# Test-time training with the rate joined to norm weight and target, masks on ScalarE; weight merge and bias adds moved in the second attention

### What is the reference?

```python
def _ln_fused_l2_bwd(x, target, gamma, beta):
    D = x.shape[-1]
    mu = x.mean(-1, keepdims=True)
    std = jnp.sqrt(x.var(-1, keepdims=True) + EPS)
    xh = (x - mu) / std
    gxh = (gamma * xh + beta - target) * gamma
    return (D * gxh - gxh.sum(-1, keepdims=True) - xh * (gxh * xh).sum(-1, keepdims=True)) / (D * std)

def step(carry, x):
    W1_s, b1_s = carry
    xq, xk, xv, eta_mb = x
    Z1 = xk @ W1_s + b1_s
    grad = _ln_fused_l2_bwd(Z1, xv - xk, ln_w, ln_b)
    Attn1 = jnp.tril(xq @ xk.swapaxes(-1, -2))
    b1_bar = b1_s - jnp.tril(eta_mb) @ grad
    Z1_bar = xq @ W1_s - eta_mb * Attn1 @ grad + b1_bar
    last_eta = eta_mb[:, :, -1, :, None]
    W1_new = W1_s - (last_eta * xk).swapaxes(-1, -2) @ grad
    b1_new = b1_s - jnp.sum(last_eta * grad, axis=-2, keepdims=True)
    out = xq + _ln(Z1_bar, ln_w, ln_b)
    return ((W1_new, b1_new), out)
```

```python
kv_latent = x @ W_to_kv.T
c = kv_latent @ W_compress.T
mu = jnp.mean(c, axis=-1, keepdims=True)
var = jnp.mean((c - mu) ** 2, axis=-1, keepdims=True)
ch = (c - mu) * jax.lax.rsqrt(var + LN_EPS) * ln_gamma + ln_beta
...
z = o @ W_comp2lat.T
out = z @ W_to_kv + z @ W_out_res.T + b_out_res
```

### Which lines change?

In test-time training VectorE multiplies the squared norm weight and the target by the learning rate ahead of the statistics of the step (`gain_rate`, `aim_rate`), so that the gradient comes out scaled; a new `u2` = u / std and `Hr` = H / std replace `u_rate` and the product of G with the rate. The masks for keys and queries are written by ScalarE, eight copies for keys and two for queries per step, each scaled by one column of the mask, two steps ahead; GpSimd keeps `k_tok` alone. In the second attention the loads that the merge needs get a semaphore of their own, the merge goes behind the second group of transposes, the norm no longer follows it on ScalarE, and GpSimd adds the bias to x after the compressed rows are normalized. The diff leaves out the declarations of tiles and semaphores.

```diff
@@ -1864,26 +1865,10 @@
                 pool.iota(steps_of[:, :], [[1, MB]], base=1, channel_multiplier=0,
                           allow_small_or_imprecise_dtypes=True).then_inc(consts, 1)
                 pool.wait_ge(w_in, 16 * len(loads))
-                pool.wait_ge(proj_ready, 2 * PROJ)
                 pool.wait_ge(prep, 16)
-
-                def spread(out, src, mask, heads):
-
-                    return pool.tensor_tensor(out, spread_over(src, 2, heads),
-                                              spread_over(spread_over(mask, 1, src.shape[1]), 3, MB), ALU.mult)
 
                 for m in range(STEPS2):
                     p = m % 2
-                    if m >= 2:
-                        pool.wait_ge(z_done, m - 1)
-                    for b, at in enumerate(tokens(m)):
-                        spread(k_wide[:, p, b * DC:(b + 1) * DC], kT[:, :, at], con["row_head"][:, :], 8).then_inc(k_ready, 1)
-                    if m >= 3:
-                        pool.wait_ge(out_done, m - 2)
-                    for b, at in enumerate(tokens(m)):
-                        spread(q_wide[:, m % 3, b * DC:(b + 1) * DC, :].rearrange("p a (g t) -> p a g t", g=TG), qT[:, :, at],
-                               con["row_group"][:, 0::TD], TG).then_inc(q_ready, 1)
-
                     if m % SPAN == 0:
                         pool.wait_ge(pack_in[m // SPAN], 16 * B * 8)
                     if m >= 2:
...
@@ -1958,8 +1943,8 @@
 
                 def loss(m):
 
-                    pe.wait_ge(k_ready, B * (m + 1))
-                    pe.wait_ge(q_ready, B * (m + 1))
+                    pe.wait_ge(k_ready, 8 * (m + 1))
+                    pe.wait_ge(q_ready, TG * (m + 1))
                     pe.wait_ge(w_ready, m + 1)
                     for a in range(NB):
                         for k in range(2):
...
@@ -2084,6 +2069,24 @@
                                    ACT.Sigmoid).then_inc(lr_staged, 1)
                 act.wait_ge(consts, 4)
                 act.wait_ge(prep, 10)
+                act.wait_ge(proj_ready, 2 * PROJ)
+
+                def masked(m):
+
+                    at = slice(m * MB, (m + 1) * MB)
+                    k_in = kT[:, :, :].rearrange("p c (b s) -> p b c s", b=B)[:, :, :, at]
+                    q_in = qT[:, :, :].rearrange("p c (b s) -> p b c s", b=B)[:, :, :, at]
+                    for h in range(8):
+                        act.activation(k_wide[:, m % 2, :, h, :].rearrange("p (b c) t -> p b c t", b=B), k_in, ACT.Copy,
+                                       scale=con["row_head"][:, h:h + 1]).then_inc(k_ready, 1)
+                    if m >= 3:
+                        act.wait_ge(out_done, m - 2)
+                    for k in range(TG):
+                        act.activation(q_wide[:, m % 3, :, k * MB:(k + 1) * MB].rearrange("p (b c) t -> p b c t", b=B), q_in,
+                                       ACT.Copy, scale=con["row_group"][:, k * TD:k * TD + 1]).then_inc(q_ready, 1)
+
+                masked(0)
+                masked(1)
                 act.wait_ge(b_upd_done, 1)
                 act.activation(b_now[:, 0, :], ps[0:8, B_BANK, 0:NGRP * TD], ACT.Copy).then_inc(b_ready, 1)
                 for m in range(STEPS2):
...
@@ -2098,6 +2101,8 @@
                         act.wait_ge(b_upd_done, m + 1)
                         act.wait_ge(base_done, m)
                         act.activation(b_now[:, m % 2, :], ps[0:8, B_BANK, 0:NGRP * TD], ACT.Copy).then_inc(b_ready, 1)
+                    if m + 2 < STEPS2:
+                        masked(m + 2)
                 act.wait_ge(zT_ready, STEPS2)
                 for i in range(PROJ):
                     c, ch = i % DC, i // DC
...
@@ -2222,6 +2227,15 @@
                     if m >= 2:
                         outputs_in(m - 2)
 
+                    if m % SPAN == 0:
+                        dve.wait_ge(pack_in[m // SPAN], 16 * B * 8)
+                    speed = spread_over(packed[:, :, m, LR_AT], 3, TD)
+                    dve.tensor_tensor(gain_rate[:, :, :].rearrange("p (b k) e -> p b k e", b=B),
+                                      spread_over(gain[:, :, :], 1, B), speed, ALU.mult).then_inc(scaled_ready, 1)
+                    dve.tensor_tensor(aim_rate[:, :, :].rearrange("p (b k) e -> p b k e", b=B),
+                                      packed[:, :, m, C_AT].rearrange("p b (k e) -> p b k e", e=TD), speed,
+                                      ALU.mult).then_inc(scaled_ready, 1)
+
                     dve.wait_ge(sq_ready, m + 1)
                     dve.tensor_reduce(sumsq[:, :], sq[:, :, :], AX.X, ALU.add).then_inc(sumsq_ready, 1)
...
@@ -2233,44 +2247,35 @@
                                                  z[:, :, g0 * TD:(g0 + 1) * TD], ALU.mult, ALU.add).then_inc(Zc_ready, 1)
                     dve.wait_ge(root_ready, m + 1)
                     dve.reciprocal(rroot[:, :], root[:, :]).then_inc(rroot_ready, 1)
-
+                    dve.wait_ge(scaled_ready, 2 * m + 2)
                     dve.wait_ge(Zc_ready, TG * (m + 1))
-                    dve.tensor_tensor(Zg[:, :, :].rearrange("p (b k) e -> p b (k e)", b=B),
-                                      Zc[:, :, :].rearrange("p (b k) e -> p b (k e)", b=B),
-                                      spread_over(gain[:, :, :].rearrange("p k e -> p (k e)"), 1, B),
-                                      ALU.mult).then_inc(Zg_ready, 1)
+                    dve.tensor_tensor(Zg[:, :, :], Zc[:, :, :], gain_rate[:, :, :], ALU.mult).then_inc(Zg_ready, 1)
                     dve.wait_ge(rroot_ready, m + 1)
-                    dve.tensor_tensor(u[:, :, :], Zc[:, :, :], spread_over(rroot[:, :], 2, TD), ALU.mult).then_inc(u_ready, 1)
-                    if m % SPAN == 0:
-                        dve.wait_ge(pack_in[m // SPAN], 16 * B * 8)
-                    dve.tensor_tensor(rate[:, :].rearrange("p (b k) -> p b k", b=B), packed[:, :, m, LR_AT],
-                                      rroot[:, :].rearrange("p (b k) -> p b k", b=B), ALU.mult).then_inc(rate_ready, 1)
+                    by_row = spread_over(rroot[:, :], 2, TD)
+                    dve.tensor_tensor(u[:, :, :], Zc[:, :, :], by_row, ALU.mult).then_inc(u_ready, 1)
                     dve.wait_ge(Zg_ready, m + 1)
-                    dve.tensor_tensor(G[:, :, :], Zg[:, :, :], spread_over(rroot[:, :], 2, TD), ALU.mult).then_inc(G_step, 1)
+                    dve.tensor_tensor(H[:, :, :], Zg[:, :, :], by_row, ALU.mult).then_inc(H_step, 1)
                     dve.wait_ge(u_ready, m + 1)
-                    dve.wait_ge(rate_ready, m + 1)
-                    dve.tensor_tensor(u_rate[:, :, :], u[:, :, :], spread_over(rate[:, :], 2, TD), ALU.mult).then_inc(u_rate_ready, 1)
-
-                    dve.wait_ge(G_step, 2 * m + 1)
-                    in_b = G[:, :, :].rearrange("p (b k) e -> p b (k e)", b=B)
-                    dve.tensor_tensor(in_b, packed[:, :, m, C_AT], in_b, ALU.subtract).then_inc(G_step, 1)
-                    dve.wait_ge(G_step, 2 * m + 2)
-                    dve.tensor_tensor(Gu[:, :, :], G[:, :, :], u[:, :, :], ALU.mult).then_inc(Gu_step, 1)
-                    dve.tensor_reduce(sumG[:, :], G[:, :, :], AX.X, ALU.add).then_inc(sumG_ready, 1)
-                    dve.wait_ge(Gu_step, 2 * m + 1)
-                    dve.tensor_reduce(sumGu[:, :], Gu[:, :, :], AX.X, ALU.add).then_inc(sumGu_ready, 1)
-                    dve.wait_ge(sumG_ready, m + 1)
-                    dve.scalar_tensor_tensor(G[:, :, :], spread_over(sumG[:, :], 2, TD), -1.0 / TD, G[:, :, :], ALU.mult,
-                                             ALU.add).then_inc(cut_ready, 1)
-                    dve.wait_ge(sumGu_ready, m + 1)
-                    dve.wait_ge(u_rate_ready, m + 1)
-                    dve.tensor_tensor(Gu[:, :, :], u_rate[:, :, :], spread_over(sumGu[:, :], 2, TD),
-                                      ALU.mult).then_inc(Gu_step, 1)
-                    dve.wait_ge(cut_ready, m + 1)
-                    dve.tensor_tensor(G[:, :, :], G[:, :, :], spread_over(rate[:, :], 2, TD), ALU.mult).then_inc(cut_rate_ready, 1)
-                    dve.wait_ge(Gu_step, 2 * m + 2)
-                    dve.wait_ge(cut_rate_ready, m + 1)
-                    dve.tensor_tensor(g[:, p], Gu[:, :, :], G[:, :, :], ALU.subtract).then_inc(g_ready, 1)
+                    dve.tensor_tensor(u2[:, :, :], u[:, :, :], by_row, ALU.mult).then_inc(u2_ready, 1)
+                    dve.wait_ge(H_step, 2 * m + 1)
+                    dve.tensor_tensor(H[:, :, :], aim_rate[:, :, :], H[:, :, :], ALU.subtract).then_inc(H_step, 1)
+                    dve.wait_ge(H_step, 2 * m + 2)
+                    dve.tensor_tensor(Hu[:, :, :], H[:, :, :], u[:, :, :], ALU.mult).then_inc(Hu_step, 1)
+                    dve.tensor_tensor(Hr[:, :, :], H[:, :, :], by_row, ALU.mult).then_inc(Hr_step, 1)
+                    dve.wait_ge(Hu_step, 2 * m + 1)
+                    dve.tensor_reduce(sumHu[:, :], Hu[:, :, :], AX.X, ALU.add).then_inc(sumHu_ready, 1)
```

(81 more changed lines are left out.)

### What does the profiler show before the change?

The page is one execution under the profiler, slowest core; times in us unless marked ns, Lnnn a source line. Parts: engine busy times, 40 slices in busy tenths (PEclk is TensorE's granted clock), DMA queues, the critical chain, the costliest instruction groups (busy, mean ns, idle before and its releaser), DMA issues. The chain is left out here.

```text
span 2433.5 us, 38258 instructions
## 1 busy us (share of the span) xinstructions
PE 1807.6 (74%) x14281; PEld 1271.1 (52%) x14281; DVE 1325.4 (54%) x3460; ACT 643.3 (26%) x1198; POOL 739.9 (30%) x1025
## 2 busy tenths in 40 slices
PE   4699999987995546662996878888875895955652
PEld 2344444665773235552575657777753464534542
DVE  4476677241223599998314267777777404463222
ACT  2145655322221433331211111111121211433220
POOL 4211111022005146660310044444410002026884
PEclk9789999988997879996997955555567896868897
DMA  3701020073322112211001800000000000076856
GB/s 102 153 10 48 7 53 2 1 272 106 101 63 82 35 49 73 79 52 35 1 1 34 142 2 2 2 2 2 2 1 26 12 1 24 1 200 145 179 94 154
DMA packets 113233, 142.94 MB, mean 59 GB/s; under 512 B 36663, under 2 KB 93532, under 8 KB 112924
## 3 DMA queue, kind: packets, MB, share of 16 engines
q1 hardware_dynamic: 95516, 111.13, 16.4%
q0 software_dynamic: 15360, 27.28, 5.5%
q10 hardware_dynamic: 2176, 2.10, 0.3%
HBM read 97.42 MB, written 43.02 MB: 58 GB/s over the span
## 5 line engine op out<-in xcount | busy, mean ns | idle before, releaser
L577 DVE TENSOR_REDUCE a_negmax<-ps 128x1 f32<-128x512 f32 (+3 forms) x384 | 207.3, 555 | 82.9 <-PE ps L408 37.6
L1228 POOL TENSOR_TENSOR s_drive<-s_size,s_b_wide 128x1024 f32<-128x1024 f32 x64 | 150.6, 2354 | 138.2 <-DVE s_h L1383 70.9
L543 ACT ACTIVATE a_prob<-ps 128x1024 f32<-128x1024 f32 (+1 forms) x192 | 155.3, 810 | 109.9 <-PE ps L438 71.5
L1283 PE MATMUL ps<-ident,s_part 128*128 128x128 f32 x1024 | 130.3, 281 | 64.9 <-DVE s_part L1391 64.9
L1283 PEld LDWEIGHTS ps<-ident,s_part 128*128 128x128 f32 x1024 | 124.2, 195 | 75.5 <-DVE s_part L1391 70.8
L1383 DVE TENSOR_TENSOR_SCAN s_h<-ps,s_drive 128x1024 f32<-128x1024 f32 x64 | 146.6, 2290 | 2.6 <-POOL s_drive L1228 2.6
L97 PE MATMUL ps<-ident,xn 128*128 128x128 f32 x224 | 45.8, 370 | 119.9 <-DVE xn L84 118.3
L405 PE MATMUL ps<-a_k_stack,a_q_stack 96*128 96x512 bf16 (+3 forms) x384 | 131.0, 344 | 4.6 <-DVE a_negmax L577 2.8
L1427 PE MATMUL ps<-xnT,f_w1T 128*128 128x512 f32 x256 | 115.7, 613 | 11.6 <-DVE f_w2T L2414 7.6
L1438 PE MATMUL ps<-f_w2T,f_hT 128*128 128x256 f32 x512 | 116.7, 386 | 5.2 <-DVE f_hT L1620 5.2
L1979 PE MATMUL ps<-t_g,t_k_tok 128*64 128x8 f32 x1024 | 65.8, 255 | 69.2 <-DVE t_g L2273 69.2
(11 more groups left out here) (462 smaller groups left out, 4119.5 us busy)
## 6 DMA issues: line engine op xcount, KB each, us to landing
s_b_wide<-s_b_rows SPq DMA_DIRECT2D x32, 512.0 KB, 3.7
m_w_gu<-L_ffn_gate_up SPq DMA_DIRECT2D x64, 192.0 KB, 3.3
a_parts<-a_part SPq DMA_DIRECT2D x48, 128.0 KB, 2.0
a_q_stack<-a_parts SPq DMA_DIRECT2D x96, 64.0 KB, 3.0
a_k_stack<-a_parts SPq DMA_DIRECT2D x96, 64.0 KB, 3.1
m_w_d<-L_ffn_down SPq DMA_DIRECT2D x64, 96.0 KB, 3.9
m_w<-L_ffn_w13T SPq DMA_DIRECT2D x2, 2728.0 KB
m_xe_rows<-m_zeros SPq DMA_DIRECT2D x13, 384.0 KB, 5.7
```

Source lines behind the costliest of these rows:

```text
L543: act.activation(prob[:, s % 2, i % 2 * 2:i % 2 * 2 + 2, q0:CH], ps[:, bank:bank + 2, q0:CH], ACT.Exp).then_inc(exp_ready, 1)
L577: dve.tensor_reduce(negmax[:, g % 2, r, h, i:i + 1], ps[:, PIECE_BANK + every % 2, 0:w], AX.X, ALU.max, negate=True).then_inc(max_ready, 1)
L1228: pool.tensor_tensor(drive[:, s % 2, :], dtx[:, c, span(i)], b_wide[:, i % WIDE, :], ALU.mult).then_inc(drive_ready, 1)
L1283: mm = pe.matmul(y_at(t, s % DC), part[:, s % 2, t * P:(t + 1) * P], ident[:, :], start=False, stop=s % PER_B >= PER_B - DC, skip_group_ch ...
```

### How fast was the old version?

| what | value |
|---|---|
| time, median of 3 runs (lowest, highest) | 2439.85 us (2439.01, 2442.27) |
| the profiled execution's own time, and its span | 2435.73 us, 2433.5 us |
| busy: PE, DVE, ACT, POOL | 1807.6, 1325.4, 643.3, 739.9 us |
| first and last start of the key/query matmuls (L1966) | 1408.5, 1794.3 us |
| GpSimd's mask products for keys (L1872) | 128, 619 ns each |
| second attention, first load to first score matmul | 2018.1 to 2082.1 us |
| granted TensorE clock, 1425 to 1800 us | 0.50 |

### What was expected?

The prediction took the test-time-training loop as a dependent ring, 64 steps of 6.07 us, with VectorE's chain releasing g. Terms: 27 (loop) - 1.5 (start) + 9.5 (second attention) = 35 us saved, so about 2405 us, range 2386 to 2416.

### What happened to the run time?

New time over old: 0.9887, so faster.

| what | before | after |
|---|---|---|
| time, median (lowest, highest) of 4 runs each | 2439.97 us (2439.01, 2442.27) | 2412.77 us (2411.18, 2414.48) |
| ratio, 95% interval | | 0.9887 (0.9870 to 0.9904) |
| span of the profiled execution | 2433.5 us | 2409.3 us |

A forecast was written before the change was run, and what follows sets the result against it.

The forecast's parts named there:

- The pause behind GpSimd: Training loop: GpSimd's mask products delay VectorE's chain; Zg takes 0.36 us against 0.21 us, u starts as they end.
- The loop's term: Training loop: shorter VectorE chain without mask pauses puts g about 2.7 us after the square, saving 0.42 us per step, 27 us.
- The start of the loop: Ahead of the training loop: two steps of masks cost about 3 us once, half won back in the first steps.
- The ScalarE copies: Training loop: ten small copies per step, some 2.2 us, fit inside the 5.15 us in which ScalarE idles.
- The strongest way to slower: Training loop: at 0.6 us per strided ScalarE copy, a step needs 6.8 us, total about 2475 us; slower given 0.04.
- The second attention: Second attention: norm's root starts about 12 us earlier, the merge between transposes gives back about 2.5 us; net 9.5 us.
- The bias adds: Second attention: moved to run beside work that reads PSUM, they should cost nothing.

### Why the kernel became faster, and by less than forecast

The kernel went from 2439.97 to 2412.77 us. The forecast was 2405 us with a range of 2386 to 2416 us: direction and range held, the gain forecast was 35 us and the measured one 27 us. The range held by its width, as one term of the sum, the loop's, was 7 us too large.

**The main cause** has two parts. In the training loop VectorE no longer pauses behind GpSimd's mask products, and its chain of arithmetic is shorter, which gives the smaller share; in the second attention the norm no longer waits for a weight merge that waited for every load. In the profiled executions the loop gave 20.0 us, the second attention 10.2 us, and 3.6 us were lost at the loop's start and 2.0 us behind it. With the second attention alone put back, the kernel took 2421.94 us, 9.2 us more. The loop's share splits in a table of four kernels, each loop taken from the first to the last start of the key matmuls:

| loop, us | masks on GpSimd | masks on ScalarE |
|---|---|---|
| old arithmetic | 385.8 | 369.9 |
| new arithmetic | 377.2 | 365.8 |

Moving the masks is worth 15.9 us with the old arithmetic and 11.4 us with the new; the new arithmetic is worth 8.6 us with the masks on GpSimd and 4.1 us with them on ScalarE. The two overlap by 4.5 us, 0.07 us per step. With the masks on GpSimd, u starts when the key masks end, 1.25 us after the square, with either arithmetic. Without them it starts 1.10 us after the square with the old arithmetic and 1.17 us after it with the new one, since Zg ahead of it has a second wait there (see below): what this wait costs is hidden in the pause. When GpSimd wrote the same products into tiles that nobody reads, and ScalarE the real masks, the loop went back from 365.8 to 375.7 us, with the same step of 5.93 us as with the real masks on GpSimd. So it is the presence of the products and not a wait for their data.

**The pause behind GpSimd was read rightly.** The forecast held that GpSimd's mask products delay VectorE's chain. It named Zg, which took 0.36 us where its like took 0.22 us, and u, which started when GpSimd's product ended. After the change Zg takes 0.23 us. What paused were operations with two inputs in SBUF; the reductions and the operations that read z in PSUM did not change their times. The Trainium skill, on the page "SBUF — State Buffer", section "Who interferes with whom", says that "A DVE instruction with two SBUF inputs contends with a GpSimd instruction that reads SBUF". The traces agree with that for Zg (0.36 us beside GpSimd's products, 0.23 us without them). Not every such meeting cost something: in the kernel before, the operation that takes the mean off G ran at 0.21 us beside the two query masks, and with the new arithmetic and the masks on GpSimd the product with sumHu ran at 0.22 us beside them and the operation behind it took 0.32 us. I expected 2428 us of that kernel and it took 2419.0 us.

**The loop's term was too large, and this is the step that failed.** The forecast laid out the new chain with 0.13 us between independent and 0.26 us between dependent operations, had g 2.7 us after the square, and so 0.42 us per step or 27 us. Measured were 2.82 us after the square, 0.30 us per step and 20.0 us for the loop. The layout left out the price of a second semaphore wait ahead of an instruction. Zg, behind two waits, started 0.19 us after the reciprocal, and g, behind two, 0.32 us after the last term. The second of these gaps stood in the kernel before as well, where g, behind two waits too, started at 1609.68, 0.31 us after this line:

```profile
1609.37 0.21 DVE L2270 TENSOR_TENSOR t_G<-t_G,t_rate 128x64 f32<-128x64 f32 x1
```

In a kernel with one wait less at each of the two places the gaps were 0.12 and 0.25 us. One of the waits had been moved to the first reduction, and that now started 0.08 us later. Net the step fell from 5.77 to 5.69 us and the loop by 5.2 us. The Trainium skill says in "Perfetto Trace Analysis", section "Identifying Dependency Chains", that instructions that wait for several engines "may have EventSemaphore instructions inserted prior to the instruction". Here both semaphores of Zg, and both of g, are VectorE's own, and the traces have such an instruction all the same, 0.02 us long: the wait that comes second in the program. Zg and g start 0.07 us after it, and it waits there for what comes last. Ahead of the product with sumHu it waits for u2, which has long been written, and the product starts 0.12 to 0.13 us after the operation before it, with no delay. So it is not each second wait that costs the 0.07 us, but one that is itself the last to be met.

**The start of the loop was under-priced.** The forecast took 3 us once, half of it won back in the first steps. The first key matmul came 3.6 us later than before, and of the loop's 20.0 us only 1.1 us go beyond 63 times 0.30 us, so the net is 2.5 us and not 1.5 us. The 20 copies took 4.8 us, 0.24 us each. With half of them moved into step 0 the first key matmul started 2.1 us sooner after the last copy of qT, and the kernel took 2409.26 us.

**The ScalarE copies stayed off the path, as forecast.** Ten of them take 2.6 us (2.2 us forecast), and ScalarE still idled 2.47 us ahead of the square. The strongest way to slower needed 0.6 us per copy; one takes 0.33 us. The Trainium skill, "ScalarE: Activation LUTs", section "What ACT_TABLE_LOAD costs", puts an activation at 186 ns + 0.833 N ns plus about 93 ns for a pointer operand, an estimate of 332 ns at 64 elements; the trace has 331 ns.

**The second attention was right in mechanism and size.** The forecast let the norm's root start 12 us earlier, once it no longer waits for the weight merge, and let the merge take back 2.5 us between the transposes: 9.5 us. The root started 12.0 us earlier, 1.8 us were given back, and the stretch became 10.2 us shorter. Of the 12.0 us, 1.3 us are the load of ScalarE's table, which stood between the merge's copies and the root and now runs beside VectorE's statistics; the forecast had them in its 12 us without naming them. The bias adds, moved behind the normalization, cost nothing: from the first score on both kernels take 351.4 us. They also no longer slow the normalizing operations, 0.33 us each and 0.69 us before, which the forecast did not name. TensorE sets the pace there, 2.07 us for two tiles, so this saves little but the 0.35 us that TensorE had waited for the second group.

**What stays open.** Between the loop and the second attention the code is the same, but the stretch took 223.8 us before and 225.8 us after. The traces keep step for the first 60 us. Then, at the start of a part that TensorE sets the pace of, the granted clock was 0.92 over 4 us before (1856 to 1860 us) and 0.58 in their like after the change (1840 to 1844 us), and the last operations there came 1.3 us later. Some 50 us on, at the start of the next such part, it was 1.00 before (1908 to 1912 us) and 0.68 after (1892 to 1896 us), and the distance became 2.0 us. So the 2.0 us are a later return of the clock to its higher level; why it came later no run tells. Over all kernels run here the stretch took 223.8 to 225.9 us.

### What carries over to other kernels?

An engine off the critical path can sit on it all the same: before an operation is made shorter, look at which of its repetitions run with and without a neighbour's work beside them, as the last two steps of the old loop did. When a chain of short operations is laid out from a trace, count the semaphore waits ahead of each: a second one cost about 0.07 us here wherever it was also the last to be met, and nothing where its semaphore had long been reached. Counting two producers on one semaphore took it away from g. Loads that a small early product needs deserve a semaphore of their own.

### What did the runs show of the hardware?

The same code ran at either level of TensorE's clock from one kernel to the next. The second attention's stretch up to its first score took 53.8 us in the changed kernel, where the granted clock stayed at 0.50 (1.2 GHz) through its transposes, and 49.7 us with the old arithmetic in the loop, where the transposes went from 1.12 us for four to 0.66 us on the way, with a granted clock of 1.00 from 2027 to 2032 us (2.4 GHz):

```profile
2012.00:2030.50 18.50, 18.08 (x166) 14.70 (x166) 4.48 (x14) 5.17 (x10) 0.00 (x0) 0.50 0.21 63
```

```profile
2025.60 1.12 PE L2578 MATMUL ps<-ident,xn 128*128 128x128 f32 x4
2026.64 0.68 PE L2566 MATMUL ps<-a_w_in_comp,xnT 128*64 128x32 f32 x16
...
2027.25 0.66 PE L2578 MATMUL ps<-ident,xn 128*128 128x128 f32 x4
```

The first fence is the view by stretches of the changed kernel (us, busy time of PE, PEld, DVE, ACT and POOL, granted clock, share of DMA, GB/s), the second the timeline of the kernel with the old arithmetic. No instruction of this stretch differs between the two. The 4.1 us that the clock gave back there are as much as the 4.1 us that the old arithmetic cost in the loop, so in the totals the two hide each other. The stretch ahead of the loop moved as well, though no kernel changed it: up to the last copy of qT it took 1405.8 us in the kernel before, 1406.2 us in the changed kernel and in the one with the second attention put back, and 1408.9 to 1410.1 us in the other five. In the end the profiled executions of the two kernels were 2.7 us apart (2409.3 and 2412.0 us) and their medians 0.8 us (2412.77 and 2413.56 us). The second attention's stretch was short where the masks were on GpSimd (49.8 us) and with the spare products (49.6 us), too, so the totals of these kernels do not measure what the pauses cost. Differences of a few microseconds between such kernels are therefore read from the stretch that was changed and not from the total.
